# Small loads on ScalarE's queue, x and the GRU weights loaded first, modulation products made behind the GRU

**Profiler page.** How to read it: one execution, slowest core, us unless ns; L and a number is a source line. 1 busy time by engine, 2 the same in 40 slices (tenths; PEclk the granted TensorE clock), 3 DMA queues, 4 the chain that set the end, 5 groups by cost and what they waited for, 6 DMA issues and landing times.

```text
span 1877.3 us, 36848 instructions
## 1 busy us (share of the span) xinstructions
PE 1760.3 (94%) x15111; PEld 1470.7 (78%) x15111; DVE 1190.5 (63%) x2671; ACT 846.9 (45%) x1852; POOL 386.2 (21%) x276
## 2 busy tenths in 40 slices
PE   6999799899999999999999999999999975799998
PEld 6999688778777777887787788778778852599998
DVE  4444334466846666774667577575856656688887
ACT  2355454344345434444543443454344321377776
POOL 0145300040004003100400220040013004133333
PEclk9999799999999999999999999999999996799999
DMA  7138544243342324333332333243243200000000
GB/s 293 50 151 322 220 158 169 79 174 119 113 158 106 142 77 171 132 117 120 128 135 90 150 143 113 93 177 133 71 157 135 91 9 1 1 19 18 18 21 21
DMA packets 43583, 215.71 MB, mean 115 GB/s; under 512 B 4300, under 2 KB 12200, under 8 KB 22440
## 3 DMA queue, kind: packets, MB, share of 16 engines
q1 hardware_dynamic: 43432, 213.58, 30.9%
HBM read 188.01 MB, written 25.56 MB: 114 GB/s over the span
## 4 chain that ended last, share of the span: by engine, by line
PE 68%; DVE 12%; issue 9%; POOL 5%; ACT 4%; DMA 1%; SPq 0%; POOLq 0%; ACTq 0%; DVEq 0%
PE bank L853 25%; PE bank L919 14%; PE bank L902 6%; PE bank L804 5%; PE bank L794 5%; DVE arena L1581 4%; POOL arena L730 2%; PE bank L996 2%; PE bank L943 2%; PE bank L893 2%; PE bank L843 2%; PE bank L1021 1%; PE bank L988 1%; PE bank L1012 1%; PE bank L832 1%
## 5 line engine op out<-in xcount | busy, mean ns | idle before, releaser
L853 PE MATMUL bank<-xm_high,w_ring 128*128 128x512 f32 x1024 | 338.2, 401 | 6.4 <-DVE xm_low L1608 4.0
L1213 ACT ACTIVATE arena<-bank,col 128x512 f32<-128x512 f32 x256 | 173.9, 689 | 306.9 <-PE bank L853 306.8
L853 PEld LDWEIGHTS bank<-xm_high,w_ring 128*128 128x128 f32 x1024 | 194.4, 190 | 52.9 <-ACT arena L1213 5.4
L678 POOL TENSOR_TENSOR rstd<-spread,minus_half 128x4 f32<-128x4 f32 x24 | 24.3, 1012 | 948.7 <-DVE spread L1517 750.8
L853 PE MATMUL bank<-xm_low,w_ring 128*128 128x512 f32 x512 | 201.3, 393 | 0.0
L678 POOL TENSOR_TENSOR rstd<-ss,minus_half 128x32 f32<-128x32 f32 x32 | 172.8, 5429 | 110.9 <-DVE ss L1614 110.9
L919 PE MATMUL bank<-split,w_out 128*128 128x512 f32 x768 | 190.1, 398 | 0.0
L1581 DVE STREAM_TRANSPOSE arena<-arena 32x512 f32<-32x512 f32 x256 | 179.9, 703 | 5.4 <-PE bank L1012 0.6
L919 PEld LDWEIGHTS bank<-split,w_out 128*128 128x128 f32 x768 | 140.0, 188 | 36.5 <-issue 7.8
L853 PE MATMUL bank<-w_ring,xm_high 128*128 128x512 f32 x512 | 161.4, 396 | 0.0
L1213 ACT ACTIVATE arena<-bank 128x512 f32<-128x512 f32 x176 | 103.7, 594 | 123.3 <-PE bank L853 78.1
(11 more groups left out here) (153 smaller groups left out, 3193.6 us busy)
## 6 DMA issues: line engine op xcount, KB each, us to landing
w_ring<-w_parts SPq DMA_DIRECT2D x128, 1024.0 KB, 5.9
w_out<-w_parts SPq DMA_DIRECT2D x32, 1024.0 KB, 4.8
w_parts<-split SPq DMA_DIRECT2D x40, 512.0 KB, 3.4
arena<-in_L_cond_qkv_w SPq DMA_DIRECT2D x12, 512.0 KB, 9.4
arena<-in_x SPq DMA_DIRECT2D x4, 1024.0 KB, 8.4
out_x<-arena SPq DMA_DIRECT2D x32, 128.0 KB, 1.7
arena<-in_L_cond_out_w SPq DMA_DIRECT2D x1, 2048.0 KB, 9.4
arena<-in_L_cond_ffn_w SPq DMA_DIRECT2D x4, 512.0 KB, 7.2
```

The source lines that it names most:

```text
L678: pool.tensor_tensor(dst, src, minus_half[:, 0:n], ALU.pow).then_inc(dst_ready.sem, 1)
L853: last = mm(ps[:, :], narrow(c, n), wide(c, w), start=((c, n, w) == (0, 0, 0)), stop=((c, n, w) == last_pass))
L1213: act.activation(dst, ps[:, 0:width], func, **kw).then_inc(ring.emptied_sem["act"], 1)
```

**Timings so far.**

| what | before |
|---|---|
| median of 3 runs | 1878.91 us |
| profiled execution, its own time | 1879.07 us |
| its span | 1877.3 us |
| TensorE busy (matmul) | 1760.3 us, 94% |
| TensorE share of the chain that ended last | 68% |
| first x transpose on TensorE starts | 12.56 us |
| first GRU product starts | 33.62 us |
| last GRU product ends, by the chain of waits | 205.75 us |
| DMA traffic from 10 to 28 us, slices of 1.5 us | 380 to 437 GB/s |
| granted TensorE clock, 34 to 200 us | 1.00 |
| granted TensorE clock, 215 to 235 us | 0.66 |

**Reference program.**

```python
def cell(h, x):                                    # GRU, h starts as cond, 32 steps over time
    gi, gh = x @ W_ih + b_ih, h @ W_hh + b_hh
    i_r, i_z, i_n = split(gi, 3); h_r, h_z, h_n = split(gh, 3)
    r, z = sigmoid(i_r + h_r), sigmoid(i_z + h_z)
    return (1 - z) * tanh(i_n + r * h_n) + z * h
x = x + scan(cell, cond, x)
ada = (cond @ ada_w + ada_b)[:, None, :]           # 256 -> 1536, six parts of 256
shift1, scale1, gate1, shift2, scale2, gate2 = split(ada, 6)
...                                                # DiT block: attention (16 heads of 128), MLP of 1024
scale, shift = split(cond @ W_emb + b_emb, 2)      # 256 -> 512
...                                                # x = x + attention block (16 heads of 16), W_qkv, W_out
...                                                # x = x + 32 Runge-Kutta steps of a coupled net (coupling, tanh)
```

**Change tried.** The loads of cond and of 12 small rows move from SyncE's queue to ScalarE's. SyncE's queue now begins with x, then the coupling matrix, then `w_ih` and `w_hh`; `ada_w` and `W_emb` follow in pieces, into arena space not used by the GRU stage and into the tiles `w_qkv2` and `w_out2`. The coupling matrix is transposed behind x. The modulation products leave the setup: two groups of four tiles run behind the last GRU step, two behind `lead_tokens(0)`, in banks 4 to 7, with their evictions placed between VectorE's first steps of lot 0. `w_out2` and `w_qkv2` are loaded once all four groups are done. VectorE adds the identity to `w_out2` behind `lot(0, None)`, and TensorE waits for that before `lot(1, 0)`.

```diff
-        ada_w = view("ada_w", 16384, 3072).rearrange("p (c n) -> p c n", c=C)
-        w_emb = view("w_emb", 19456, 1024).rearrange("p (c n) -> p c n", c=C)
+        ada_w = (view("ada_w", 18176, 12 * P), w_qkv2[:, :, :].rearrange("p c n -> p (c n)"))
+        w_emb = (view("w_emb", 19712, 4 * P), w_out2[:, :, :].rearrange("p c n -> p (c n)"))
...
-        order = ["turn", "coup"] + [f"x{i}" for i in range(X_PAIRS)] + [f"mod{i}" for i in range(4)]
+        order = ["turn"] + [f"x{i}" for i in range(X_PAIRS)] + ["coup"]
...
         def _(sp):
-            sp.dma_start(cond, A["cond_2048"]).then_inc(cond_in.sem, 16)
...
             for i in range(4):
                 sp.dma_start(x_rows[:, 8 * i:8 * i + 8, :], A["x"][:, 8 * i:8 * i + 8, :]).then_inc(x_in[i].sem, 16)
-                if i == 0:
-                    sp.dma_start(coup_rows, A["L3_cond_coupling"].rearrange("(c p) n -> p c n", p=P)).then_inc(coup_in.sem, 16)
-            sp.dma_start(ada_w, A["L1_cond_ada_w"].rearrange("(c p) n -> p c n", p=P)).then_inc(ada_in.sem, 16)
-            sp.dma_start(w_emb, A["L2_cond_W_emb"].rearrange("(c p) n -> p c n", p=P)).then_inc(emb_in.sem, 16)
+            sp.dma_start(coup_rows, A["L3_cond_coupling"].rearrange("(c p) n -> p c n", p=P)).then_inc(coup_in.sem, 16)
             sp.dma_start(w_ih, A["L0_cond_W_ih"].rearrange("(c p) n -> p c n", p=P)).then_inc(gru_in.sem, 16)
             sp.dma_start(w_hh, A["L0_cond_W_hh"].rearrange("(c p) n -> p c n", p=P)).then_inc(gru_in.sem, 16)
-            sp.dma_start(w_out2[:, :, :], A["L2_cond_W_out"].rearrange("(c p) n -> p c n", p=P)).then_inc(lot_w2_in.sem, 16)
-            sp.dma_start(w_qkv2[:, :, :], A["L2_cond_W_qkv"].rearrange("(c p) n -> p c n", p=P)).then_inc(lot_w_in.sem, 16)
+            for c in range(C):
+                sp.dma_start(ada_w[c], A["L1_cond_ada_w"][c * P:(c + 1) * P, :]).then_inc(ada_in.sem, 16)
+                sp.dma_start(w_emb[c], A["L2_cond_W_emb"][c * P:(c + 1) * P, :]).then_inc(emb_in.sem, 16)
...
             unit_out(0)
-            sp.wait_ge(kept_out.sem, 16)
+            sp.wait_ge(mod_filled.sem, 4)
+            sp.dma_start(w_out2[:, :, :], A["L2_cond_W_out"].rearrange("(c p) n -> p c n", p=P)).then_inc(lot_w2_in.sem, 16)
+            sp.dma_start(w_qkv2[:, :, :], A["L2_cond_W_qkv"].rearrange("(c p) n -> p c n", p=P)).then_inc(lot_w_in.sem, 16)
...
+        mod_bank = (bank[4], bank[7], bank[6], bank[5])
...
             gru_hidden(1, T - 1)
-            pe.wait_ge(lot_w_in.sem, 16)
-            pe.wait_ge(set_dve.sem, SET_DVE + 1)
+            def modulation(k):
+                free = ((r_ready, 2), (r_used, 2), (pre_ready, 2), (z_ready, 2))[k]
+                pe.wait_ge(free[0].sem, free[0].at(T - 1, free[1]))
+                pe.wait_ge(*((ada_in.sem, 16 * C) if k < 3 else (emb_in.sem, 16 * C)))
+                ps = mod_bank[k]
+                for j in range(4 * k, 4 * k + 4):
+                    for c in range(C):
+                        w = ada_w[c][:, j * P:(j + 1) * P] if j < 12 else w_emb[c][:, (j - 12) * P:(j - 11) * P]
+                        last = mm(ps[:, (j % 4) * B:(j % 4 + 1) * B], w, condT[:, c, :], start=(c == 0), stop=(c == C - 1))
+                last.then_inc(mod_filled.sem, 1)
+            modulation(0)
+            modulation(1)
...
             lead_tokens(0)
+            modulation(2)
+            modulation(3)
             lead_features(0)
             for h in range(AHEAD):
                 q_and_k_next(-1, h)
+            pe.wait_ge(mod_evicted.sem, 4)
             lot(0, None)
+            pe.wait_ge(lot_w_in.sem, 16)
+            pe.wait_ge(mod_evicted.sem, 5)
             for s in range(1, LOTS):
...
         def _(act):
+            act.dma_start(cond, A["cond_2048"]).then_inc(cond_in.sem, 16)
...
+            for name, arg in names.items():
+                act.dma_start(row(name), A[arg].rearrange("(c p) -> c p", p=P)).then_inc(rows_in.sem, 16)
...
+            act.wait_ge(kept_out.sem, 16)
             stage(0)
...
         def _(dve):
...
             one.start(0)
-            lead_norm(0)
+            modulation(0)
+            modulation(1)
+            lead_norm(0, lambda: modulation(2))
+            dve.wait_ge(mod_evicted.sem, 3)
             lead_mod(0)
             lead_low(0)
+            modulation(3)
+            dve.wait_ge(mod_evicted.sem, 4)
+            for c in range(C):
+                link(dve.tensor_scalar(mod[:, SCALE3 + c, :], mod[:, SCALE3 + c, :], column("g_norm", c), None, ALU.mult))
             dve.wait_ge(zeroed.sem, 2)
             lot(0, None)
+            dve.wait_ge(lot_w2_in.sem, 16)
+            for c in range(C):
+                ins = dve.tensor_tensor(w_out2[:, c, c * P:(c + 1) * P], w_out2[:, c, c * P:(c + 1) * P], ident[:, :], ALU.add)
+            ins.then_inc(mod_evicted.sem, 1)
             for s in range(1, LOTS):
```

More of the change, by code:

```diff
@@ L456, in build @@
         zeroed = sem("zeroed")
+        mod_filled, mod_evicted = sem("mod_filled"), sem("mod_evicted")
         drive_ready, consts3, shift_ready = sem("drive_ready", C), sem("consts3"), sem("shift_ready")
@@ L704, in _ @@
             pool.memset(probT, 0.0).then_inc(zeroed.sem, 1)
+            pool.wait_ge(mod_filled.sem, 4)
             pool.memset(v_wide, 0.0).then_inc(zeroed.sem, 1)
@@ L756, in _ @@
             pe.transpose(ps[:, 256:256 + N_ROWS], rows[0:N_ROWS, :], ident[0:N_ROWS, 0:N_ROWS]).then_inc(set_filled.sem, 1)
[L757 to L762, removed]
             for i in range(X_PAIRS):
@@ L770, in _ @@
                 last.then_inc(set_filled.sem, 1)
[L771 to L780, removed]
+            pe.wait_ge(coup_in.sem, 16)
+            ps = set_fill(pe, "coup")
+            for c in range(C):
+                for j in range(C):
+                    last = pe.transpose(ps[:, c * D + j * P:c * D + (j + 1) * P], coup_rows[:, j, c * P:(c + 1) * P], ident[:, :])
+            last.then_inc(set_filled.sem, 1)
             pe.wait_ge(gru_in.sem, 32)
@@ L1176, in filled_set @@
                 return set_bank[name]
+            act.dma_start(cond, A["cond_2048"]).then_inc(cond_in.sem, 16)
+            names = {"b_ih": "L0_cond_b_ih", "b_hh": "L0_cond_b_hh", "ada_b": "L1_cond_ada_b", "qkv_b": "L1_cond_qkv_b",
+                     "out_b": "L1_cond_out_b", "ffn_b1": "L1_cond_ffn_b1", "ffn_b2": "L1_cond_ffn_b2",
+                     "b_emb": "L2_cond_b_emb", "g_norm": "L2_cond_g_norm", "bias": "L3_cond_bias"}
+            for name, arg in names.items():
+                act.dma_start(row(name), A[arg].rearrange("(c p) -> c p", p=P)).then_inc(rows_in.sem, 16)
+            for name, arg in (("g_q", "L2_cond_g_q"), ("g_k", "L2_cond_g_k")):
+                src = A[arg].rearrange("(a o d) -> a o d", a=1, o=1).to_broadcast([1, HC, DH2])
+                act.dma_start(row(name).rearrange("a (h d) -> a h d", d=DH2), src).then_inc(rows_in.sem, 16)
             for i in range(1, X_PAIRS, 2):
@@ L1434, in _ @@
             link(dve.tensor_scalar(k_mask[:, :], k_mask[:, :], column("g_k"), None, ALU.mult))
-            ps = filled_set("coup")
-            dve.tensor_copy(coupT[:, :, :].rearrange("p c n -> p (c n)"), ps[:, :]).then_inc(set_dve.sem, 1)
             for i in range(0, X_PAIRS, 2):
@@ L1439, in _ @@
                 dve.tensor_copy(x_feat[:, :, 2 * i:2 * i + 2, :], ps[:, :].rearrange("p (c t b) -> p c t b", c=C, t=2)).then_inc(set_dve.sem, 1)
[L1440 to L1455, removed]
+            ps = filled_set("coup")
+            dve.tensor_copy(coupT[:, :, :].rearrange("p c n -> p (c n)"), ps[:, :]).then_inc(set_dve.sem, 1)
             dve.wait_ge(set_act.sem, SET_ACT)
@@ L1459, in _ @@
                 dve.tensor_copy(h_buf[:, 0, c, :], condT[:, c, :]).then_inc(h_ready.sem, 1)
[L1461 to L1467, removed]
             with dve.Fori(0, T // 2) as i:
@@ L1596, in add_tokens, with lead_norm @@
                 ring.wait_emptied(dve, turn, name, 1)
-            def lead_norm(s):
+            def lead_norm(s, meanwhile=lambda: None):
                 ring1.wait_emptied(dve, s - 1, "xin", 1)
-                normalise(s, x0_of[s % 2], lead_spread_ready, lead_rstd_ready, lead_xn_ready)
+                normalise(s, x0_of[s % 2], lead_spread_ready, lead_rstd_ready, lead_xn_ready, meanwhile)
             def lead_mod(s):
@@ L1721, in lot, with modulation @@
                 assert not second or two.k == CHAIN2, two.k
+            def modulation(k):
+                dve.wait_ge(mod_filled.sem, k + 1)
+                for j in range(4 * k, 4 * k + 4):
+                    src = mod_bank[k][:, (j % 4) * B:(j % 4 + 1) * B]
+                    bias = column("ada_b", j) if j < 12 else column("b_emb", j - 12)
+                    if j // 2 * 2 in (SCALE1, SCALE2, SCALE3):
+                        ins = dve.tensor_scalar(mod[:, j, :], src, bias, 1.0, ALU.add, ALU.add)
+                    else:
+                        ins = dve.tensor_scalar(mod[:, j, :], src, bias, None, ALU.add)
```

(14 more changed lines are left out.)

**After the run.** The kernel needs nearly the same time, 0.46% less.

| what | before | after |
|---|---|---|
| median of 6 runs each | 1880.05 us | 1871.98 us (1867.58 to 1874.25) |
| ratio, 95% interval | | 0.9954 [0.9940, 0.9967] |
| profiled execution, span | 1877.3 us | 1871.2 us |
| first x transpose starts | 12.56 us | 15.28 us |
| first GRU product starts | 33.62 us | 26.13 us |

The kernel became faster by about 8 us of the 12.7 forecast. The two profiled executions differ by less, 6.1 us of span, and all positions in the table are theirs. The table gives the place of each term: a lead of 7.5 us at the start of the GRU, 9.0 us at lot 0's first gate, 9.7 us at its second, and 6.8 us at the last gate. Two changes of 0.7 us (a gain between lot 0's gates, a loss behind the last gate) were not followed up.

What follows compares the result with a forecast made beforehand. The prediction took the start of the GRU to be bound by loads and serial setup work. Its terms, 14.1 - 2.1 - 0.3 + 1 = 12.7 us saved, gave 1866.2 us; it predicted 1866 us, range 1861 to 1872.

Steps and rivals of the forecast that it cites:

- The GRU starts 14 us earlier, at 19.5 us.: Start of the GRU: first GRU product expected at 19.5 us, 14 us earlier, entering the sum as 14.1 us.
- The small loads share the DMA engines with x.: Start of the kernel: cond and the rows share DMA engines with x, so TensorE begins at about 10 us, not 7.
- The loads up to `w_hh` land at about 18.5 us.: SyncE's queue ahead of the GRU: x, coupling matrix and GRU weights, 6.0 MB, take 14 to 15 us, landing about 18.5 us.
- The product groups fit into idle TensorE behind the GRU.: Behind the GRU: four modulation groups, a quarter of 7.40 us each, fit idle times of 4.25 and 4.43 us.
- The 0.3 us forecast for a late eviction: Behind the GRU: group 2's eviction may delay the normalised tiles by 0.3 us.
- A busier TensorE keeps more of its clock, 1 us.: TensorE after the GRU: being busier, it should keep more of its clock, counted as a gain of 1 us.
- The new wait between lots 0 and 1 costs 2.1 us.: Between lots 0 and 1: TensorE stands for two gate operations and the identity add, a cost of about 2.1 us.
- Slower, if the small loads queue behind x until about 24 us.: Kernel start: x transposes end near 33 us, only the new wait remains, 1881 us; chance of slower 0.02.

**Why the prediction was right, and where it was mis-sized.**

The main cause of the gain is that the modulation products and their evictions left the setup stage and went into time in which TensorE idled behind the GRU. With only these put back ahead of the GRU, the kernel took 1881.96 us instead of 1871.98, 1.0010 [1.0001, 1.0020] of the kernel before: nothing of the gain was left. That run keeps the late small loads and the new wait between lots 0 and 1. The direction was right for that reason. The gain came out at 8 us instead of 12.7. The 1871.98 us lie inside the range of 1861 to 1872 by 0.02 us, with single runs from 1867.58 to 1874.25 us, and that they lie inside is luck.

The new order of the weight loads was needed beside it, by an estimate from the trace before: there `w_hh` was issued at 10.19 us and landed 18.3 us later, so with the loads in their old order the GRU could not have started before about 28.5 us, against 26.13 us. No run has tried the moved products with the old order.

*The GRU starts 14 us earlier, at 19.5 us.* Mis-sized: it started at 26.13 us in one profile and 25.22 us in another, 7.5 and 8.4 us earlier than the 33.62 us of before. The step that failed put the small loads (cond and the rows), moved to ScalarE's queue, at about 10 us. The last landed at 14.67 and 13.52 us, against 7.17 us before. TensorE transposes them ahead of x, so x, issued 5 us earlier, waited behind them. The forecast also let the x transposes start at 10 us and end near 18, which gives them 8 us, where the trace before had 9.28 us for them and the trace after 9.54 us. With only the order of the transposes turned round, x first, the GRU started at 18.59 us and the kernel took 1865.37 us, 6.6 us less. That is what it cost to take the late small loads first, and 1865.37 us is close to the 1866 us of the forecast.

*The small loads share the DMA engines with x.* The mechanism was named in the prediction, only too cheap. Issued beside x's loads, the last small load took 8.23 us to land. From the same queue with x held back it took 1.77 us. The Trainium skill, page "DMA: Bandwidth & Descriptors", section "Issuing engines are not separate DMA queues", says that transfers started by different engines run on the same 16 DMA engines and interleave, and that a second issuing engine saves issue time only. This trace agrees: x was issued at 0.80 us instead of 5.95, and cond took 6.1 us to land instead of 2.1.

*The loads up to `w_hh` land at about 18.5 us.* Right in the figure: with x taken first, TensorE waits for `w_hh`, issued at 4.07 us, 14.48 us long, until 18.55 us. The working was incomplete: its two terms, an issue at about 1 us and 14 to 15 us of transfer, add up to 15 to 16 us, and it does not say where the other 2.5 to 3.5 us come from.

*The product groups fit into idle TensorE behind the GRU.* Right. From the first GRU product to lot 0's first query and key product it took 188.5 us, against 188.8 us before, with four more product groups in it. The 0.3 us forecast for a late eviction did not appear.

*A busier TensorE keeps more of its clock, 1 us.* Right in sign, and about right in size in the changed kernel itself. The granted clock around the start of lot 0 was 0.89 instead of 0.68, and lot 0's first 72 products took 18.26 us on the chain instead of 19.47. With the products back in the setup the clock there was 0.72. From the first GRU product to lot 0's first gate it took 301.2 us in two profiles of the changed kernel, 302.2 with the products back in the setup and 302.7 before. So the moved products gave back 1.0 us in that stretch, and 0.5 us of the difference from before has another cause, which is open. The size does not hold in every run: with x first the stretch took 301.8 us, and with x held back until the small loads had landed 302.6.

*The new wait between lots 0 and 1 costs 2.1 us.* Right by the times, somewhat more in the profiles. TensorE stood 1.95 us for two gate operations and the identity add. With the add moved ahead of lot 0's first gate the gap closed and the kernel took 1869.55 us, against 1871.77 us of the changed kernel beside it: 2.2 us. In the profiles the stretch from lot 0's second gate to the last gate became 2.8 us shorter by it (1168.4 us against 1171.2).

*Slower, if the small loads queue behind x until about 24 us.* The mechanism came, by less than half: 7.5 us later than before in the first profile, not 17.

What stays open is the size of the queue change alone. With the small loads back at the head of SyncE's queue the GRU started at 23.12 us, 3.0 us earlier than in the first profile after, but the median was 1872.35 us, no better. With x held back until they had landed it started at 24.49 us, and the kernel took 1872.78 us; in that profile the lead of 1.6 us at the GRU had shrunk to 0.2 us at lot 0's first gate. Times of one kernel spread over 2 to 7 us here, so differences of 2 to 3 us between separate sets of few runs are not settled. What can be said is that no run shows a gain from moving these loads to the second queue as long as TensorE takes them first.

**What to carry to other kernels.**

Work that does not feed a serial stage is worth moving from ahead of it into idle time behind it, and the size of the gain is set by what then ends last ahead of the stage (here 8 us, and 15 us by the median once x was taken first). A second queue does not make small loads independent: when they stand first in the consumer's order they hold up the work on the stream. Letting the consumer take the stream first gave 6.6 us here; issuing the small loads ahead of the stream started the GRU 3.0 us earlier in one profile and showed no gain in the median. A setup step moved to a boundary between stages should be signalled well ahead of it, since here the wait at the boundary showed up whole (2.2 us).

**What the runs showed of the hardware.**

Thirteen loads, together some 0.18 MB on ScalarE's queue, beside a stream of about 420 GB/s on SyncE's queue: the last landed 8.23 us after its issue, and 1.77 us after it with the stream held back. In four profiles with all loads issued together and TensorE taking these loads first, the first transpose started between 13.5 and 14.7 us.

TensorE's clock: in the kernel after the granted clock was 1.00 from 202.0 to 209.0 us. TensorE then idled 4.18 us before lot 0's first product, and the first products ran at the lower level: 0.50 from 214.6 to 218.1 us, and 1.00 from there to 232 us. In the kernel before, the granted clock was 0.50 from 222.4 to 228.5 us, behind an idle time of 4.01 us. The timeline of the kernel after shows the change of pace:

```profile
214.63 0.80 PE L846 MATMUL bank<-xm_high,w_ring 128*128 128x512 f32 x1 [4.18 <-DVE xm_low L1592]
...
215.65 1.05 PE L846 MATMUL bank<-xm_high,w_ring 128*128 128x512 f32 x2
...
219.58 0.61 PE L846 MATMUL bank<-xm_high,w_ring 128*128 128x512 f32 x2
```

Two products took 1.05 us at 215.65 us and 0.61 us four microseconds later. With the products moved into the idle time the slow stretch was 3.5 us instead of 6.1; it was not removed.
